# Order of the score units on TensorE in two attention layers: by kind instead of alternating

### What does this kernel compute?

```python
# x: (32, 128, 128); ctx: (32, 128, 128); H = 16 heads of 8
x = x + L0_attention(layernorm(x), ctx)   # band of +-32 positions, one key/value head shared by all heads
x = x + L0_ffn(layernorm(x))              # shared part and top-1 of 8 experts, ternary weights
x = x + L1_attention(layernorm(x), ctx)   # full attention, 16 key/value heads, biases
x = x + L1_ffn(layernorm(x))              # quantised linear, depthwise convolution, silu, quantised linear
# attention:
scores = q @ k.T
o = softmax(scores) @ v
out = o @ w_o
```

### Which lines change?

In each step the units were by query 0, by key 0, by query 1, by key 1, weighted sum, by query 2, by key 2, projections of the context, by query 3, by key 3, tail. They become by key 0 and 1, by query 0 and 1, weighted sum, by query 2 and 3, by key 2 and 3, projections of the context, tail. Waits, buffers and the programs of the other engines stay as they are.

```diff
             for step in range(STEPS):
                 qm, km, nm, pv, tail, out = (batch_at(step, lag) for lag in (QUERY, KEY, MAX_TURN, WEIGH, OUT_TURN, OUT_PROJ))
+                scores_by_key(km, 0)
+                scores_by_key(km, 1)
                 scores_by_query(qm, 0)
-                scores_by_key(km, 0)
                 scores_by_query(qm, 1)
-                scores_by_key(km, 1)
                 if pv is not None:
...
                     last.then_inc(weighted, 1)
                 scores_by_query(qm, 2)
+                scores_by_query(qm, 3)
                 scores_by_key(km, 2)
+                scores_by_key(km, 3)
                 g = group_at(step, C_TURN)
...
                     mm.matmul(c_bank[0:KR, :], m.wk[layer][:, :], context(g), start=True, stop=True).then_inc(k_proj, 1)
-                scores_by_query(qm, 3)
-                scores_by_key(km, 3)
                 if pv is not None or tail is not None or out is not None or nm is not None:
```

### What does the profiler show before the change?

The page is one execution under the profiler, slowest core; times in us unless marked ns, Lnnn a source line. Parts: engine busy times, 40 slices in busy tenths (PEclk is TensorE's granted clock), DMA queues, the critical chain, the costliest instruction groups (busy, mean ns, idle before and its releaser), DMA issues. The chain is left out here.

```text
span 955.2 us, 17138 instructions
## 1 busy us (share of the span) xinstructions
PE 703.9 (74%) x5923; PEld 400.5 (42%) x5923; DVE 596.2 (62%) x1294; ACT 445.6 (47%) x954; POOL 290.1 (30%) x559
## 2 busy tenths in 40 slices
PE   0348999898836967887797652578888785699996
PEld 0125555555423423333343210367676674244443
DVE  4655555555325878878878875566666554465653
ACT  0512556665615434444444200055555564267776
POOL 3111111110035655557553533111111002345441
PEclk9976999999967977977987775799999998799997
DMA  9022222211000000000000003333333300000001
GB/s 272 23 37 39 39 39 38 38 27 24 3 0 1 1 0 1 0 0 0 0 0 0 1 0 43 46 46 46 47 46 47 46 3 2 0 1 24 12 23 34
DMA packets 33433, 25.04 MB, mean 26 GB/s; under 512 B 4560, under 2 KB 32464, under 8 KB 33360
## 3 DMA queue, kind: packets, MB, share of 16 engines
q1 hardware_dynamic: 29152, 22.29, 14.7%
q10 hardware_dynamic: 4208, 1.79, 0.8%
HBM read 8.60 MB, written 2.10 MB: 11 GB/s over the span
## 5 line engine op out<-in xcount | busy, mean ns | idle before, releaser
L641 DVE TENSOR_REDUCE a_nmax<-bank 128x4 f32<-128x384 f32 (+1 forms) x256 | 155.2, 618 | 119.9 <-PE bank L742 62.9
L545 ACT ACTIVATE a_prob<-bank 128x512 f32<-128x512 f32 x256 | 151.8, 598 | 137.5 <-PE bank L762 72.1
L949 DVE TENSOR_TENSOR e_h1m<-e_h,e_masks 128x1024 f16<-128x1024 f16 x128 | 110.4, 914 | 0.5 <-PE bank L1142 0.5
L358 POOL TENSOR_TENSOR a_mean<-a_bn 128x4 f32<-128x4 f32 x16 | 7.2, 450 | 297.0 <-DVE a_bn L344 297.0
L1445 PE MATMUL bank<-c_taps,c_xp 128*128 128x512 f32 x192 | 91.6, 614 | 5.5 <-ACT c_xp L1423 5.5
L1142 PE MATMUL bank<-e_h1m,w_t 128*128 128x512 f16 x256 | 74.2, 407 | 26.7 <-DVE e_h1m L949 26.7
L745 PE MATMUL bank<-a_ks,a_qs 127*128 127x128 f16 x512 | 53.4, 231 | 34.2 <-issue 27.4
L784 PE MATMUL bank<-a_prob,a_vs 128*32 128x128 f32 (+1 forms) x1536 | 71.0, 319 | 0.8 <-ACT a_o_t L545 0.6
L1132 PE MATMUL bank<-e_hm,w_t 128*128 128x512 f16 x256 | 65.2, 389 | 8.0 <-DVE e_hm L939 7.8
L1063 ACT ACTIVATE e_masks<-bank 128x512 f16<-128x512 f32 x64 | 36.5, 596 | 45.8 <-PE bank L1125 45.8
L819 PE MATMUL bank<-gather,a_wv 128*128 128x72 f32 x256 | 41.6, 285 | 21.0 <-ACT a_wv L545 21.0
(11 more groups left out here) (228 smaller groups left out, 1424.9 us busy)
## 6 DMA issues: line engine op xcount, KB each, us to landing
a_qs<-a_hi SPq DMA_DIRECT2D x32, 128.0 KB
a_qs<-a_lo SPq DMA_DIRECT2D x32, 128.0 KB
x_res<-in_x SPq DMA_DIRECT2D x8, 256.0 KB, 6.7
a_ctx_tok<-in_ctx SPq DMA_DIRECT2D x8, 256.0 KB, 8.3
a_ks<-a_hi SPq DMA_DIRECT2D x16, 128.0 KB
a_ks<-a_lo SPq DMA_DIRECT2D x16, 128.0 KB
out_x<-x_res SPq DMA_DIRECT2D x8, 256.0 KB, 2.3
w_nat<-in_w2e SPq DMA_DIRECT2D x1, 1024.0 KB, 8.6
```

The lines of the kernel that those rows point to most:

```text
L545: return f.activation(out, in_, func, **more)
L641: v.tensor_reduce(nmax[t % 2][:, 4 * u:4 * u + 4], src, AX.X, ALU.max, negate=True).then_inc(maxed, 1)
L949: v.tensor_tensor(h1m[k % 4][:, :, :], h1[g.slot][:, :, f, :], masks[g.slot][:, e, :].unsqueeze(1).to_broadcast([P, 2, GT]), ALU.mult).the ...
```

### How fast was the old version?

| what | before |
|---|---|
| time, median of 3 | 957.04 us (956.64 to 958.0) |
| profiled execution, its own time | 956.92 us |
| profiled execution, span | 955.2 us |
| TensorE matmuls busy | 703.9 us (74%) |
| VectorE busy | 596.2 us (62%) |
| ScalarE busy | 445.6 us (47%) |
| layer 0 attention, 130 to 170 us | TensorE 36.51, VectorE 22.56, ScalarE 23.74 of 40 us; clock 1.00 |
| layer 1 attention, 680 to 720 us | TensorE 33.23, VectorE 26.28, ScalarE 22.75 of 40 us; clock 0.96 |

### Did it help?

The edit cost 0.56% of the run time.

| | before | after |
|---|---|---|
| time, median (14 executions each, on the same chips) | 957.83 us (954.94 to 960.12) | 962.97 us (960.07 to 966.21) |
| ratio, 95% interval | | 1.0056 (1.0041 to 1.007) |
| profiled execution, its own time; span | 956.92; 955.2 us | 964.03; 962.3 us |
| layer 0, first by-query unit to last gather | 196.1 us | 199.3 us |
| layer 1, first by-query unit to last gather | 202.2 us | 204.6 us |

The two layers lose 3.2 and 2.4 us, together 5.6 us, about the timed difference (0.56% of 957.8 us is 5.4 us). The profiled executions stand 7.1 us apart; the other 1.5 us lie outside the score steps, where the change has no part (1.1 us of it in the stretch from the last gather of layer 0 to the first score unit of layer 1, 334.8 us before and 335.9 us after).

A forecast was written before the change was run, and what follows sets the result against it. TensorE was taken as bound by a loop through ScalarE in both attention layers, with the transfer setting layer 1's group. About +7 us in layer 0 and 0 to +2 us in layer 1 gave 964 us, between 955 and 974 us.

The forecast's parts named there:

- What is put ahead of by-key unit 2 is paid by the step: Both attention layers: the gather waits for a ScalarE chain from by-key unit 2; by-query unit 3 ahead costs about 0.30 us.
- +0.38 us for three steps of four in layer 0, -0.1 us for the fourth, about +7 us: Layer 0: three steps lengthen, the key-projection step shortens as score units fill its idle; +1.0 us a group, +7 us with fill and drain.
- By-query unit 3 would stall in layer 1: Layer 1: the row maximum of unit 1, needed by unit 3, ends about half a microsecond later, so unit 3 stalls.
- Layer 1 nearly cancels, 0 to +2 us, because the transfer sets the group: Layer 1: ordinary steps lose about 0.75 us; two by-key units inside the 2.49 us copy wait win about 0.65 us.
- The shortened wait keeps the clock up and no later step gives it back, 954 us: Layer 1, strongest opposite case: it wins 8 us or more, kernel about 954 us; faster by over 0.2% was given 0.19.

### Why was the prediction nearly right in time, and what its terms were worth?

The forecast was 964 us, slower, and 962.97 us was measured against 957.83 us. The forecast rise was 7 us from 957.04 us, the measured one 5.1 us. That 964 and 963 lie so close is in part luck: the forecast gave layer 0 more than twice its loss (7 us for 3.2 us) and layer 1 too little (0 to 2 us for 2.4 us), the profiled execution lost another 1.5 us outside both layers, and the kernel before took 0.8 us more in the later executions than in the three that the forecast started from.

**The main cause, as shown.** In an ordinary step the tail begins with a gather matmul that waits for a chain through ScalarE: by-key unit 2, its exponential, the copy of the weighted sum. That chain takes 1.35 us in layer 0 in every order tried. The change moves its start from 1.30 to 1.87 us behind the weighted sum, because by-query unit 3 now stands ahead of it. Of those 0.57 us, 0.16 us is the room that unit takes when nothing holds it (by-key unit 2 starts at 1.46 us with the second half of the change alone, and that kernel took 964.0 us against 958.0 us). The other 0.41 us come from the two halves together: the by-key units at the opening delay the by-query units and their row maxima, and unit 3 waits for one of them inside the chain. With the opening alone changed the kernel took 943.4 us: the maximum was as late, but unit 3 stood behind by-key unit 2. With by-key 2 and 3 put ahead of by-query 2 and 3 and nothing else altered, both costs went and the kernel took 932.9 us.

**"What is put ahead of by-key unit 2 is paid by the step."** Right as a rule, but the unit by itself cost 0.16 us in layer 0, less than the 0.34 us that the new opening gives. Only with the wait for the row maximum did the cost come to 0.57 us, so in layer 0 the direction hung on that wait.

**"+0.38 us for three steps of four in layer 0, -0.1 us for the fourth, about +7 us."** The mechanism was right, the size was off: three steps lost 0.23 to 0.26 us, the fourth won 0.17 us, and the layer lost 3.2 us. The missing term is a gain. Two by-key and then two by-query units take 0.98 us to the weighted sum where the alternating order took 1.22 us, and the next step begins 0.10 us sooner behind the gather. The prediction let the opening cost the same in both orders. With the opening alone changed, that gain of 0.34 us came through in full in the ordinary steps of layer 0 (4.57 against 4.91 us). In the change it was eaten by the 0.41 us for the row maximum. The prediction, in turn, put too little on by-key unit 2, 0.38 us where the trace has 0.57 us.

**"By-query unit 3 would stall in layer 1."** Right: it waits 0.38 us for a row maximum there, and 0.76 us in the third step of a group. That third step lost most, 1.12 us. It does not need the later by-query units: with the opening put back the wait was 0.76 us too, and the kernel before waited 0.53 us at the same unit, but behind by-key unit 2. In layer 0, where the forecast named no stall, the unit waits 0.21 us.

**"Layer 1 nearly cancels, 0 to +2 us, because the transfer sets the group."** The reason was right, and the layer lost 2.4 us, 1.1 us of it in its fill. Ordinary steps lost 2.1 us in each group, but the kernel before stood waiting for the key and query copies at each group start, and that wait was used up. With the key copies shortened in both kernels the part between first and last gather differed by 8.2 us instead of 1.3 us, so the full copies hid most of the cost. One step of the argument failed: the two by-key units were to run inside the wait and save 0.65 us. No such wait is left; the longer steps used it up first.

**"The shortened wait keeps the clock up and no later step gives it back, 954 us."** Half of it happened. Before, the granted clock stood at half (1.2 of 2.4 GHz) in the microsecond from 693, after TensorE had been idle for 2.28 us, and averaged 0.97 from 650 to 700 us; after the change it was 1.00 from 650 to 750 us. But the ordinary steps, 2.1 us a group longer, gave the gain back.

### What carries over to other kernels?

Where an engine runs a fixed program, ask of every unit which chain through another engine hangs on it, and put the unit that feeds the chain the engine will next wait for straight behind the last fixed point; units that nothing waits for soon belong into that wait. A unit that itself waits for another engine must not stand ahead of it: its wait is then added to the chain. A change that looks cheap may be so only because a transfer hides it, and its price returns when that transfer is made shorter.

### What did the runs show of the hardware that was not expected?

Order alone changes TensorE's time: by key, by key, by query, by query took 0.98 us to the next block in layer 0, and by query, by key, by query, by key 1.22 to 1.23 us, with the same instructions. In the alternating order of the kernel before, the weight loads of the second by-query unit of a step stand idle first:

```profile
140.35 0.39 PE L758 MATMUL bank<-a_qs,a_ks 128*128 128x512 f16 x1
...
140.67 0.23 PEld L742 LDWEIGHTS bank<-a_ks,a_qs 127*64 127x64 f16 x8 [0.23 <-issue]
```

The by-query unit begins 0.32 us behind the start of the by-key unit ahead of it. In the change the second of two by-key units is followed by 16 such weight loads in one block, and the weighted sum starts 0.46 us behind the first of their matmuls. What inside the engine makes the difference was not tried.

The half clock did not follow the length of the wait before it. In the kernel before, after an idle time of 2.28 us, the matmuls of a by-key unit took 311 ns each at the group start at 693 us (granted clock 0.50); after one of 2.32 us at 717.8 us they took 218 ns (granted clock 1.00). With the second half of the change alone, one step of layer 0 began at 0.50 after an idle time of 1.16 us, while the same step of the kernel before ran at 1.00 after 1.42 us.
